# Self-attention of layer 0 with one instruction order per engine instead of a shared one, Q and K projected two steps ahead, output copied by VectorE

**Profiler page.** The page is one execution under the profiler, slowest core; times in us unless marked ns, Lnnn a source line. Parts: engine busy times, 40 slices in busy tenths (PEclk is TensorE's granted clock), DMA queues, the critical chain, the costliest instruction groups (busy, mean ns, idle before and its releaser), DMA issues.

```text
span 1298.2 us, 18687 instructions
## 1 busy us (share of the span) xinstructions
PE 1113.7 (86%) x6378; PEld 668.4 (51%) x6378; DVE 763.5 (59%) x1429; ACT 671.9 (52%) x1448; POOL 457.5 (35%) x396
## 2 busy tenths in 40 slices
PE   2688888888888888899999998568999999897996
PEld 1455555555555555576766665342343433453454
DVE  3566666666666666635666753127799976665001
ACT  2466666666666666523444442113677767565221
POOL 3455555655555555422232221531011111223012
PEclk9799999999999999999999997785799999999998
DMA  4311111111111111110010000053032110220000
GB/s 117 65 33 34 33 34 29 27 29 32 33 34 33 33 34 33 33 42 1 1 42 1 2 1 1 1 134 91 8 75 51 32 44 18 56 57 1 1 16 17
DMA packets 34284, 44.04 MB, mean 34 GB/s; under 512 B 10287, under 2 KB 16751, under 8 KB 34192
## 3 DMA queue, kind: packets, MB, share of 16 engines
q1 hardware_dynamic: 33184, 39.33, 12.6%
q0 software_dynamic: 1008, 3.53, 0.9%
HBM read 18.40 MB, written 7.66 MB: 20 GB/s over the span
## 4 chain that ended last, share of the span: by engine, by line
PE 50%; issue 17%; DVE 13%; ACT 12%; POOL 4%; SPq 2%; DMA 1%; POOLq 0%; ACTq 0%; DVEq 0%
PE out_bank L798 9%; PE score_pair L1020 6%; DVE nmax L1337 5%; PE out_bank L969 5%; PE score_pair L780 5%; ACT pt_sb L1183 4%; PE pt_bank L787 3%; PE pt_bank L948 3%; ACT arena L1179 2%; PE score_pair L827 2%; PE out_bank L844 2%; PE proj_bank L756 2%; PE score_pair L925 2%; DVE nmax L1404 2%; PE proj_bank L817 2%
## 5 line engine op out<-in xcount | busy, mean ns | idle before, releaser
L651 POOL TENSOR_TENSOR arena<-arena,rden 128x1024 f32<-128x1024 f32 x128 | 242.3, 1893 | 256.4 <-DVE rden L1341 256.4
L1179 ACT ACTIVATE arena<-score_pair,nmax 128x512 f32<-128x512 f32 x256 | 177.2, 696 | 210.9 <-DVE nmax L1337 210.0
L1337 DVE TENSOR_REDUCE nmax<-score_pair 128x1 f32<-128x512 f32 x256 | 173.7, 689 | 186.2 <-PE score_pair L780 181.1
L1404 DVE TENSOR_REDUCE nmax<-score_pair 128x2 f32<-128x1024 f32 (+1 forms) x160 | 179.0, 1134 | 51.4 <-PE score_pair L925 34.1
L780 PE MATMUL score_pair<-k_turn,split 128*128 128x512 f32 x512 | 180.3, 436 | 9.8 <-DMA k_turn<-split 9.8
L787 PE MATMUL pt_bank<-ident,arena 128*128 128x128 f32 x1024 | 154.6, 274 | 25.6 <-ACT pt_sb L1183 25.6
L787 PEld LDWEIGHTS pt_bank<-ident,arena 128*128 128x128 f32 x1024 | 122.2, 140 | 71.0 <-issue 46.0
L1252 ACT ACTIVATE arena<-pt_bank 128x512 f32<-128x512 f32 (+1 forms) x214 | 122.3, 596 | 51.7 <-PE pt_bank L948 24.5
L798 PE MATMUL out_bank<-pt_sb,v_sb 128*64 128x512 f32 x512 | 124.0, 603 | 27.8 <-ACT pt_sb L1183 26.5
L780 PEld LDWEIGHTS score_pair<-k_turn,split 128*128 128x128 f32 x512 | 84.2, 194 | 67.0 <-issue 37.1
L925 PE MATMUL score_pair<-k_turn,split 32*128 32x512 f32 x256 | 91.4, 513 | 15.0 <-issue 8.8
(11 more groups left out here) (221 smaller groups left out, 1927.8 us busy)
## 6 DMA issues: line engine op xcount, KB each, us to landing
k_turn<-split SPq DMA_DIRECT2D x128, 128.0 KB, 2.4
split<-rows_q SPq DMA_DIRECT2D x96, 64.0 KB
rows_q<-dense SPq DMA_DIRECT2D x16, 256.0 KB, 2.0
k_turn<-rows_k SPq DMA_DIRECT2D x48, 64.0 KB
rows_k<-dense SPq DMA_DIRECT2D x8, 256.0 KB, 5.0
x<-in_x SPq DMA_DIRECT2D x4, 256.0 KB, 3.3
wo_sb<-in_L_xattn_wo POOLq DMA_DIRECT2D x2, 512.0 KB, 5.2
arena<-in_L_xattn_w POOLq DMA_DIRECT2D x1, 1024.0 KB, 6.6
```

Source lines behind the costliest of these rows:

```text
L651: nc.gpsimd.tensor_tensor(pair, pair, bcast(inverse, [P, 2, S]), ALU.mult).then_inc(deep_probs, 1)
L1179: nc.scalar.activation(probs_deep[:, a, n, :], score_bank[n % 4], ACT.Exp, bias=nmax[:, a, n:n + 1], accum_out=den[:, a, n:n + 1]).then_in ...
L1337: nc.vector.reduce_max(nmax[:, a, n:n + 1], score_bank[n % 4], AX.X, negate=True).then_inc(deep_max, 1)
L1404: nc.vector.reduce_max(dst, src, AX.X, negate=True).then_inc(top_ready, 1)
```

**Old kernel.**

| | before |
|---|---|
| median of 2 runs | 1303.65 us (1297.97 to 1309.34) |
| the profiled execution | 1300.14 us, span 1298.2 us |
| mean granted TensorE clock of the span | 0.95 |
| PE, DVE, ACT, POOL busy | 1113.7 (86%), 763.5 (59%), 671.9 (52%), 457.5 (35%) us |
| row maximum L1337 (DVE), x256 | 173.7 us, mean 689 ns; idle before 186.2 us, 181.1 of it for PE score_pair L780 |
| exponential L1179 (ACT), x256 | 177.2 us, mean 696 ns; idle before 210.9 us, 210.0 of it for DVE nmax L1337 |
| normalisation L651 (POOL), x128 | 242.3 us, mean 1893 ns; idle before 256.4 us, all for DVE rden L1341 |
| copy of transposed tiles L1344 (DVE), x128 | 86.5 us, mean 676 ns |

**Task.**

```python
def _layernorm(x, g, b):
    m = jnp.mean(x, axis=-1, keepdims=True)
    v = jnp.mean(jnp.square(x - m), axis=-1, keepdims=True)
    return (x - m) * jax.lax.rsqrt(v + EPS) * g + b

def _attention(x, cond, wq, wk, wv, wo, bo):          # 16 heads of 64
    q = (x @ wq).reshape(B, Sq, N_HEADS, D_HEAD)
    k = (cond @ wk).reshape(B, Sk, N_HEADS, D_HEAD)
    v = (cond @ wv).reshape(B, Sk, N_HEADS, D_HEAD)
    attn = jnp.einsum('bqhd,bkhd->bhqk', q, k) * scale
    attn = jax.nn.softmax(attn, axis=-1)
    out = jnp.einsum('bhqk,bkhd->bqhd', attn, v).reshape(B, Sq, N_HEADS * D_HEAD)
    return out @ wo + bo

h = _layernorm(x, g1, b1)                             # x (4, 512, 128) float32
x = _attention(h, h, wq1, wk1, wv1, wo1, bo1) + x     # "self-attention 0": the stage of the change
h = _layernorm(x, g2, b2)
x = _attention(h, cond, wq2, wk2, wv2, wo2, bo2) + x  # cond (4, 77, 96)
...
x = ff + x                                            # GELU-gated, 128 -> 2x512 -> 128
...
# then a second layer: self-attention, cross-attention (16 heads of 8) and a three-matrix MLP, with a layer norm after each
```

**Modification.** Each engine gets a step string of its own (`DEEP_PE`, `DEEP_ACT`, `DEEP_DVE`, `DEEP_POOL`), and `deep_program` unrolls it. The work per step stays the same, but for `OC`, the copy of `out_bank`, which goes from ScalarE to VectorE. `QP` and `KP` are for two steps ahead (one before), and `S0` to `S3` for the next step; `VP` stays in its own step, now between `T2` and `S5`. Who must have read `proj_bank` ahead of a projection is worked out from TensorE's own order (`shared_read`). One wait of the exponentials, on the transposes that free their destination, is counted anew. The output projections (`O`), and what follows them at the stage's end, are placed anew.

```diff
--- before.py
+++ after.py
@@ -163,30 +163,32 @@
     27: "O8", 28: "O9", 29: "O10", 30: "O11", 31: "U2", 32: "N2", 33: "Y2"}
 
 
-DEEP_STEP = """S0@0 T6@2 S1@0 R3@1 T7@2 QP0@-1 QH0@-1 S2@0 T0@1 PV1@2 QS0@-1 S3@0 T1@1 KP0@-1 OC0@2 KH0@-1
-    S4@0 R0@0 T2@1 KS0@-1 S5@0 T3@1 S6@0 R1@0 WS0@-2 T4@1 VP0@0 PV0@1 S7@0 VC0@0 T5@1 R2@0"""
-DEEP_POST = "O0 O1 O2 O3 U0 O4 O5 N0 O6 Y0 O7 U1"
-
-
-def deep_order():
-
-    out = [("HS", 0, 0), ("WS", 0, 0), ("WS", 1, 0), ("QP", 0, 0), ("QH", 0, 0), ("QS", 0, 0), ("KP", 0, 0), ("KH", 0, 0), ("KS", 0, 0)]
-    posts = order_of(DEEP_POST)
-    for s in range(WIDE_STEPS + 2):
-        for kind, n, lag in tokens(DEEP_STEP):
-            if 0 <= s - lag < WIDE_STEPS:
-                out.append((kind, s - lag, n))
-                if s >= WIDE_STEPS and kind in ("T", "PV") and posts:
-                    part, m = posts.pop(0)
-                    out.append((part, 1, m))
-        if s in (4, 12, 20):
+DEEP_PE = """T1@1 S4@0 T2@1 VP0@0 S5@0 T3@1 S6@0 S7@0 QP0@-2 T4@1 T5@1 PV0@1 T6@1 S0@-1 T7@1 S1@-1 S2@-1 KP0@-2
+    T0@0 S3@-1 PV1@1"""
+DEEP_ACT = """T3@1 S4@0 QH0@-2 T5@1 S5@0 S6@0 S7@0 T7@1 KH0@-2 S0@-1 S1@-1 S2@-1 T1@0 S3@-1 VC0@-1"""
+DEEP_DVE = """S4@0 S5@0 R1@0 S6@0 T4@1 S7@0 QS0@-2 R2@0 T6@1 S0@-1 R3@0 S1@-1 S2@-1 T0@0 KS0@-2 R0@-1 S3@-1 T2@0 OC0@1"""
+DEEP_POOL = """WS0@-2 R0@1 R1@1 R2@1 R3@1"""
+DEEP_LAST_POSTS = {"pe": "Y0", "act": "Y0", "dve": "N0 U1", "pool": "U0 U1"}
+
+
+def deep_program(engine, order):
+
+    out = [("WS", 0, 0), ("HS", 0, 0)] if engine == "pool" else [("HS", 0, 0)] if engine == "act" else []
+    posts = [("O", 1, n) for n in range(8)] if engine == "pe" else []
+    for s in range(-3, WIDE_STEPS + 3):
+        if (engine == "act" and s in (2, 10, 18)) or (engine == "pool" and s in (3, 11, 19)):
             out.append(("HS", s // 8 + 1, 0))
-        if s in (8, 10, 12, 14):
+        for kind, n, lag in tokens(order):
+            if not 0 <= s - lag < WIDE_STEPS or (kind, s - lag) == ("WS", 0):
+                continue
+            if engine == "dve" and (kind, s - lag, n) == ("T", WIDE_STEPS - 1, 6):
+                out.append(("U", 1, 0))
+            out.append((kind, s - lag, n))
+            if posts and kind in ("T", "PV") and s - lag == WIDE_STEPS - 1 and (kind, n) not in (("T", 0), ("T", 1)):
+                out.append(posts.pop(0))
+        if engine == "pool" and s in (8, 10, 12, 14):
             out.append(("BI", 1, (s - 8) // 2))
-    return out + [(part, 1, m) for part, m in posts]
-
-
-DEEP = deep_order()
+    return out + posts + [(kind, 1, n) for kind, n in order_of(DEEP_LAST_POSTS[engine])]
 
 
 def wide_order():
@@ -702,7 +704,7 @@
             pool.memset(ctxT[:, :, :], 0.0).then_inc(ctx_zeroed, 1)
             for part, n in NORM_PARTS:
                 pool_norm(pool, 0, part, n)
-            for kind, i, n in DEEP:
+            for kind, i, n in deep_program("pool", DEEP_POOL):
                 pool_deep(pool, kind, i, n)
             for kind, i, n in WIDE:
                 pool_wide(pool, kind, i, n)
@@ -741,6 +743,15 @@
             return score_bank[3] if k in (1, 2) else score_bank[2 + b % 2]
 
 
+        shared = [(kind, i) for kind, i, n in deep_program("pe", DEEP_PE) if kind in ("QP", "KP", "VP")]
+
+        def shared_read(pe, kind, i):
+
+            at = shared.index((kind, i))
+            if at:
+                before, j = shared[at - 1]
+                pe.wait_ge({"QP": q_deep_low, "KP": k_deep_low, "VP": v_deep_ready}[before], j + 1)
+
         def chunk_of(n):
             return n // 4 * 2 + n % 2, n // 2 % 2
 
@@ -751,18 +762,18 @@
             if kind == "QP":
                 pe.wait_ge(w_deep_split, 2 * (i + 1))
                 pe.wait_ge(h_deep_split, b + 1)
-                wait(pe, v_deep_ready, i - 1)
+                shared_read(pe, kind, i)
                 for m, (mw, mh) in enumerate(((0, 0), (0, 1), (1, 0))):
                     last = nc.tensor.matmul(proj_bank[:, :], w_parts[:, a, mw, 0, :], h_parts[b % 2][:, mh, :], start=m == 0, stop=m == 2)
                 last.then_inc(q_deep_full, 1)
             if kind == "KP":
-                pe.wait_ge(q_deep_low, i + 1)
+                shared_read(pe, kind, i)
                 for m, (mw, mh) in enumerate(((0, 0), (0, 1), (1, 0))):
                     last = nc.tensor.matmul(proj_bank[:, :], w_parts[:, a, mw, 1, :], h_parts[b % 2][:, mh, :], start=m == 0, stop=m == 2)
                 last.then_inc(k_deep_full, 1)
             if kind == "VP":
                 pe.wait_ge(hT_ready, trn(0) + b + 1)
-                pe.wait_ge(k_deep_low, min(i + 2, WIDE_STEPS))
+                shared_read(pe, kind, i)
                 for c in range(QT):
                     last = nc.tensor.matmul(proj_bank[:, c * P:(c + 1) * P], hT[:, b, c * P:(c + 1) * P], deep_w[2][:, cols_of],
                                             start=True, stop=True)
@@ -1070,7 +1081,7 @@
             for b in range(B):
                 last = nc.tensor.transpose(pt_bank[0][0:DC, b * P:b * P + SC], ctx_sb[:, b, :], ident[0:SC, 0:SC])
             last.then_inc(ctx_tr, 1)
-            for kind, i, n in DEEP:
+            for kind, i, n in deep_program("pe", DEEP_PE):
                 pe_deep(pe, kind, i, n)
             for kind, i, n in WIDE:
                 pe_wide(pe, kind, i, n)
@@ -1175,15 +1186,12 @@
             if kind == "S":
 
                 act.wait_ge(deep_max, 8 * i + n + 1)
-                wait(act, deep_turned, 8 * (i - 2) + 7 + n // 4)
+                wait(act, deep_turned, 8 * (i - 2) + (6 if n < QT else 8))
                 nc.scalar.activation(probs_deep[:, a, n, :], score_bank[n % 4], ACT.Exp, bias=nmax[:, a, n:n + 1],
                                      accum_out=den[:, a, n:n + 1]).then_inc(deep_exp, 1)
             if kind == "T" and n % 2:
                 act.wait_ge(deep_turned, 8 * i + n + 1)
                 nc.scalar.copy(pt_deep[:, chunk_of(n)[0], chunk_of(n)[1], :], pt_bank[1][:, :]).then_inc(deep_pt_act, 1)
-            if kind == "OC":
-                act.wait_ge(deep_out, i + 1)
-                nc.scalar.copy(outs_wide[:, i, :], out_bank[:, :]).then_inc(deep_attn, 1)
             if kind == "Y":
                 act_turn(act, i, n)
 
@@ -1288,7 +1296,7 @@
             act.wait_ge(first_cols, 32)
             for b in range(B):
                 act_turn(act, 0, b)
-            for kind, i, n in DEEP:
+            for kind, i, n in deep_program("act", DEEP_ACT):
                 act_deep(act, kind, i, n)
             for kind, i, n in WIDE:
                 act_wide(act, kind, i, n)
@@ -1346,6 +1354,9 @@
                 dve_update(dve, i, n)
                 dve.wait_ge(x_upd, upd(i) + n + 1)
                 dve_stats(dve, i, n)
+            if kind == "OC":
+                dve.wait_ge(deep_out, i + 1)
+                nc.vector.tensor_copy(outs_wide[:, i, :], out_bank[:, :]).then_inc(deep_attn, 1)
             if kind == "N":
                 dve_norm(dve, i, n)
 
@@ -1521,7 +1532,7 @@
             dve.wait_ge(ctx_tr, 1)
             dve.wait_ge(ctx_zeroed, 1)
             nc.vector.tensor_copy(ctxT[:, :, 0:SC], pt_bank[0][0:DC, :].rearrange("p (b s) -> p b s", s=P)[:, :, 0:SC]).then_inc(ctx_ready, 1)
-            for kind, i, n in DEEP:
+            for kind, i, n in deep_program("dve", DEEP_DVE):
                 if (kind, i, n) == ("S", 4, 0):
                     dve_constants(dve)
                 dve_deep(dve, kind, i, n)
```

**Outcome.** The kernel now needs 7.6% less time.

| | before | after |
|---|---|---|
| median of all runs | 1303.09 us (1292.81 to 1332.48, 10 runs) | 1209.62 us (1190.46 to 1229.98, 11 runs) |
| ratio of undisturbed runs | | 0.9242, 95% interval 0.9177 to 0.9306 |
| the profiled execution | 1300.14 us, span 1298.2 us | 1199.38 us, span 1197.5 us |
| mean granted TensorE clock | 0.950 | 0.954 |

The kernel is faster by 7.6%. Applied to the 1303.65 us before, the ratio gives 1204.8 us (1196.4 to 1213.2), a gain of 99 us where 79 were forecast. The median of all runs lies above that because it counts disturbed runs too.

The account below looks back on a forecast made before the run. TensorE was to bound each self-attention 0 step: 13.3 us of work plus 0.6 for wake-ups, 13.9. Saved 32 x (16.57 - 13.9) = 85 us, less some 6: 1303.65 - 79 = 1225 us, range 1207 to 1255 (8 in 10).

Parts of the forecast that it names:

- The mechanism as forecast: Self-attention 0, steady steps: about 3.3 us of each 16.57 us step are waits; without them TensorE sets the step.
- What the forecast put first: Self-attention 0: Q and K two steps ahead, maxima and exponentials fed during TensorE's PV and transposes; step to 13.9 us.
- The step that failed: Self-attention 0: allowances against the gain, 0.6 us a step for remaining wake-ups and some 6 us for fill and drain.
- wake-ups that remain: Self-attention 0, each step: 0.6 us allowed on top of TensorE's 13.3 us, giving 13.9 us.
- a longer fill and drain: Start and end of self-attention 0: two projections of each kind before the first score, and the drain, cost some 6 us.
- the forecast's sum of pieces: Self-attention 0, one step: TensorE's scores, transposes, PV and Q, K, V projections sum to 13.3 us.
- The way to the other side: Self-attention 0: VectorE holds up all, about 5 unfilled waits of 1 us, step 16.6 us, kernel 1310 us; within 2%: 0.06.

**Why the prediction was wrong.**

**The main cause.** Most of the gain comes from the order in which ScalarE takes its operations. ScalarE takes its work in the order of its list. Before, in the one list that all engines walked, its copies of transposed tiles stood behind exponentials whose maxima VectorE had not yet taken, and TensorE needed those copies to free a bank or to start PV. With ScalarE's list alone changed in the kernel before, a step fell from 16.57 to 14.57 us, and the stage ended 59.7 us earlier, of the 97.5 us that the whole change gives it. With ScalarE's list alone replaced by TensorE's order in the kernel after, the step rose from 13.53 to 16.23 us. ScalarE's waits for maxima between 66 and 440 us went with it: 139.7 us before, none with its list alone changed and none after, 144.4 with TensorE's order put in. Such waits alone don't make a step long: in the kernel before with ScalarE's and VectorE's lists both changed, ScalarE waited for maxima for 34.3 us, TensorE waited for none of its copies, and a step was 14.22 us. The Trainium skill, page "PSUM — Partial Sum Buffer", section "Engine vs sequencer instructions", says that the queues of ScalarE, VectorE and GpSimd are strict FIFO; the trace agrees, with ScalarE idle for 1.51 us while a transposed tile that it could have copied stood ready.

**The mechanism as forecast: right in that the gain is in waits.** It was said that about 3.3 us of a step were waits, since TensorE's work sums to 13.3 us, and that in the new order TensorE would set the step. After, the chain of waits in the stage is TensorE's pieces end to end, TensorE has no idle time from 66 to 440 us, and VectorE and ScalarE are busy for 84% and 75%. Of the 3.04 us that a step lost, 2.4 are three recorded waits of TensorE in the kernel before: 0.84 and 0.88 for ScalarE's copies, and 0.68 of the V projection for K's low part. The other 0.6 is what is left over. Some of it can be named: the piece of the V projection in the chain is 1.13 us when it comes behind a wait and 0.89 when not (0.24), and what comes first behind each half PV costs 0.15 us extra as transposes where it cost 0.21 as a score tile (0.1 for the two). The last 0.3 was not traced to a piece.

What the forecast put first was the new order of TensorE's work: Q and K two steps ahead, and maxima and exponentials fed while TensorE does PV and transposes. There the weight was wrong. With TensorE's order untouched, ScalarE's own list gave 2.0 of the 3.04 us; all that came with TensorE's order gave 0.69. VectorE and ScalarE were forecast busy for 11.6 and 9.7 us of a step; by their shares of the stretch they were for 11.4 and 10.2, and both fit.

**The step that failed: what was given back.** Two terms were taken from the gain, 0.6 us a step for wake-ups that remain, and 6 us for a longer fill and drain. Neither was there as such.
- The step came to 13.53 us, not 13.9. Over the forecast's sum of pieces, 13.29, that is 0.24 us, and it is no wake-up: the transposes behind each of the two PV halves take 0.59 instead of 0.44 us (0.30), and the V projection 0.89 instead of 0.97 (-0.08). No wait remains, so there was nothing to wake up from. At 3.04 us each, the 31 steps that lie between the first unit and the last are 94.2 us, where 85 were forecast for 32: 9 us.
- The fill became 1.4 us shorter instead of longer: the first half PV starts at 60.45 instead of 61.83 us. The forecast had two projections each of Q and K ahead of the first score; in the trace only Q's second one is there, and K's comes three score tiles later (at 33.45 us). Q's ran where TensorE had stood waiting for the DMA that turns K. The kernel before, then the kernel after, on TensorE's timeline:
```profile
30.96 2.04 PE L780 MATMUL score_pair<-k_turn,split 128*128 128x512 f32 x4 [5.00 <-DMA k_turn<-split]
```
```profile
27.95 1.62 PE L767 MATMUL proj_bank<-split,k_more 128*128 128x512 f32 x3 [2.21 <-DVE k_turn L1340]
30.75 2.90 PE L791 MATMUL score_pair<-k_turn,split 128*128 128x512 f32 x6 [1.18 <-DMA k_turn<-split]
```
  The 5.00 us of waiting held the Q projection of the next unit (1.62 us), and the first scores started no later. The drain lost nothing either: from first to last half PV 96.1 us went, which is 1.9 more than 31 steps at 3.04. So beside the steps the stage gave 1.4 + 1.9 = 3.3 us where 6 were charged: 9 us again.

Together: 79 + 9 + 9 = 97 us, against 97.5 by which the stage ends earlier; the stages behind it gave 3.2 more in this pair of traces. The ratio says 99. The range, 1207 to 1255 us, began above the 1204.8 us that the ratio gives: its low end, 18 us under the middle, left room for one of the two terms to be wrong, but hardly for both.

**The way to the other side** was that VectorE would become the engine that all wait for, with five waits of 1 us for TensorE in a step. VectorE does wait, on the even transposed tiles, from 66 to 440 us of the kernel after:
```profile
DVE pt_sb L1352 <- PE pt_bank L798: 53.8, 83, 0.9
```
That is 1.9 us a step in three waits, and none reaches TensorE, which has no wait at all there. So the waits that nothing fills, on which that way rested, did not come. With VectorE put back into TensorE's own order the step stayed at 13.53 us, so VectorE's order is not delicate beside the new lists of the others.

**The parts of the change.** Moving the output copy gives nothing that shows: with the copy back on ScalarE, at the end of its step, a step is 13.53 us too. From 16.57 us, ScalarE's order takes 2.0 us, VectorE's another 0.35 (the kernel before with both, 14.22 us), and the last 0.69 came only together with TensorE's new order, GpSimd's new list and the moved copy. Of these, 0.23 are the wait of the V projection for K's low part, 0.24 the start behind that wait (1.13 against 0.89 us), and 0.1 the dearer score tiles behind the two PV halves; 0.1 is left. GpSimd's list was never tried alone, and whether Q and K need to be two steps ahead, or V only away from K, was not tried apart either. The shares depend on the order in which they are taken. VectorE's order gave 0.35 us beside the old TensorE order and nothing beside the new one.

**What to carry to other kernels.**

When one list sets the order of all engines, look for an engine that idles with a ready operation behind one that isn't; the place to look is the timeline around the few waits of the bottleneck, and the cure is to let that engine finish first what others wait for. The floor of a step is the sum of the bottleneck's pieces at the rate of the chain, not its busy time: here 13.29 us against a recorded 14.20, and 13.53 measured. If a new order leaves no wait on the bottleneck, charge nothing for wake-ups, and look whether a longer pipeline fill falls into a wait that is there anyway.

**What the runs showed of the hardware.**

TensorE's recorded busy time can be more than its work needs. The step before was recorded as 14.20 us busy and the step after, with the same work, took 13.53 us in all. Not all of the difference is in the record: the V projection held the chain for 1.13 us behind a wait and for 0.89 without one. The Trainium skill, page "Perfetto Trace Analysis", section "Tensor Engine Instruction (MATMUL, LD_WEIGHTS)", says that the profiler estimates the end time of this engine's instructions; the two figures agree with that.

The later stages, untouched in all these kernels, took 709.6 us behind the last PV at a granted clock of 0.90 (700 to 1180 us), and 739.3 and 739.8 us at 0.84 and 0.82. So the time of one run can move by 30 us with the granted clock, in code that an edit doesn't touch. The length of a step in the stage at full clock was 13.53 or 13.54 us in all three kernels in which TensorE had no wait there.
